# Slope tables written in parts, and five places moved in a planned order of work

### Which function is being tuned?

```python
# x (2, 2048) tokens, D = 256, 16 heads of 64, 2 null keys
h = take(table, x) + bias
a = layernorm(h)                                 # the attention's input
q = (layernorm(a) * norm_g + norm_b) @ Wq
k, v = split(a @ Wkv)
k, v = concat(null_k, k), concat(null_v, v)      # 2050 keys
q, k = l2norm(q) * q_scale, l2norm(k) * k_scale
sim = einsum(q, k) * 8 - slope[head] * abs(j - i)
attn = softmax(where(j > i, -max, sim))
h = h + (attn @ v) @ Wout
h = h + moe(layernorm(h))                        # top 2 of 8 experts, and a shared one
```

### What does the change do?

`tables` and `tables_k` are called once for each head of the pair, and `tables` once for each of its two tables, the right one (with the diagonal) and the left one. The right tables get a semaphore of their own; VectorE waits for each head's right table before it masks it, and for the left tables ahead of the first unit that reads them. In the plan, projections of all pairs but the first are laid 2.5 units sooner, the reciprocal and the DMA behind it 0.75 units sooner, maxima of those pairs 1.2 units later behind the turned halves, and the output projections of the last group of a pair 1.5 units later (not in the last pair).

```diff
+    FIRST_WIDE = min(n for n in range(UNITS) if not units[n][4])
...
-                halves[(t, g)] = s1 + 3.2
+                halves[(t, g)] = s1 + (3.2 if t == 0 else 4.4)
...
-            at(s0 + 3.15, "inv_l", t, ig)
-            at(s0 + 3.15 + 0.1, "spread_l", t, ig)
+            at(s0 + 2.4, "inv_l", t, ig)
+            at(s0 + 2.4 + 0.1, "spread_l", t, ig)
...
-                w0 = turn_of(max(sums_at[(t, ig)] + 11.4 + (3.5 if last else 0),
+                w0 = turn_of(max(sums_at[(t, ig)] + 11.4 + (3.5 if last else 1.5 if ig == NG - 1 else 0),
...
         attend(t, t0 + PAIR * t)
-        at(t0 + PAIR * t - 45.9 if t else -13.75, "tables", t)
-        at(t0 + PAIR * t - 45.0 if t else -11.0, "tables_k", t)
+        for hd in range(2):
+            at(t0 + PAIR * t - 45.9 if t else -13.75, "tables", t, hd, True)
+            at(t0 + PAIR * t - 43.5 + 2 * hd if t else -13.5, "tables", t, hd, False)
+            at(t0 + PAIR * t - 39.5 + 1.0 * hd if t else -11.0, "tables_k", t, hd)
     for t in range(1, PAIRS):
-        project(t, t0 + PAIR * t - 77.5, 5.0)
+        project(t, t0 + PAIR * t - 80.0, 5.0)
...
-            def tables(t):
+            def tables(t, hd, right):
...
-                need(act, a_read, 2 * UNITS * t)
-                for hd in range(2):
-                    hh = 2 * (t % NP) + hd
-                    slope = slopes[:, hh:hh + 1]
+                need(act, a_read, 2 * UNITS * t - (1 - hd if right else 0))
+                hh = 2 * (t % NP) + hd
+                slope = slopes[:, hh:hh + 1]
+                if right:
+                    nc.scalar.activation(tab_r[:, hd, :], pos[:, :], ACT.Identity, bias=back[:, hh:hh + 1], scale=slope).then_inc(tabr_ready, 1)
+                else:
                     nc.scalar.activation(tab_l[:, hd, :], pos[:, 0:512], ACT.Copy, scale=slope).then_inc(tab_ready, 1)
-                    nc.scalar.activation(tab_r[:, hd, :], pos[:, :], ACT.Identity, bias=back[:, hh:hh + 1], scale=slope).then_inc(tab_ready, 1)
...
                 if n == 0:
-                    dve.wait_ge(tab_ready, 4 * (t + 1))
                     need(dve, mk_ready, NG * t)
-                    for hd in range(2):
+                for hd in range(2):
+                    if n == 0:
+                        dve.wait_ge(tabr_ready, 2 * t + hd + 1)
                         link(nc.vector.tensor_tensor(tab_r[:, hd, WR - 128 - NN:], tab_r[:, hd, WR - 128 - NN:], mask_a[:, :], ALU.add))
-                for hd in range(2):
+                    if n == FIRST_WIDE:
+                        dve.wait_ge(tab_ready, 2 * t + hd + 1)
```

More of the change, by code:

```diff
@@ L553, in lm_tower_kernel @@
         tab_ready = sem("tab_ready")
+        tabr_ready = sem("tabr_ready")
         tabk_ready = sem("tabk_ready")
@@ L1031, in keep_l, with tables_k @@
                 nc.scalar.activation(rl[:, :], shared_of("sums", t, ig)[:, :], ACT.Copy).then_inc(l_read, 1)
-            def tables(t):
+            def tables(t, hd, right):
                 if t == 0:
                     act.wait_ge(c_pool, POOL_MASK[0])
-                need(act, a_read, 2 * UNITS * t)
-                for hd in range(2):
-                    hh = 2 * (t % NP) + hd
-                    slope = slopes[:, hh:hh + 1]
+                need(act, a_read, 2 * UNITS * t - (1 - hd if right else 0))
[4 more added lines that the diff above has]
+                else:
                     nc.scalar.activation(tab_l[:, hd, :], pos[:, 0:512], ACT.Copy, scale=slope).then_inc(tab_ready, 1)
-                    nc.scalar.activation(tab_r[:, hd, :], pos[:, :], ACT.Identity, bias=back[:, hh:hh + 1], scale=slope).then_inc(tab_ready, 1)
-            def tables_k(t):
+            def tables_k(t, hd):
                 if t == 0:
@@ L1046, in tables_k @@
                 need(act, aug_ready, NG * t)
-                for hd in range(2):
[L1048 to L1051, removed]
+                hh = 2 * (t % NP) + hd
+                slope = slopes[:, hh:hh + 1]
+                nc.scalar.activation(tab_k[:, hd, :, :], key0[:, :, :], ACT.Copy, scale=slope).then_inc(tabk_ready, 1)
+                nc.scalar.activation(tab_g[:, hd, :], group_pos[:, :], ACT.Copy, scale=slope).then_inc(tabk_ready, 1)
             def store_y(b, e):
```

### What does the profiler show before the change?

One profiled execution on the slowest core, in us unless ns is written; L12 is line 12 of the kernel. 1 busy time (PEld: TensorE's weight loads), 2 busy tenths in 40 slices (PEclk: granted clock), 3 DMA queues, 4 the chain that ended last, 5 costly groups with the idle time before them and its releaser, 6 DMA issues.

```text
span 2523.9 us, 48025 instructions
## 1 busy us (share of the span) xinstructions
PE 2303.4 (91%) x13545; PEld 1200.5 (48%) x13545; DVE 1789.2 (71%) x4950; ACT 1435.2 (57%) x3108; POOL 1550.0 (61%) x1614
## 2 busy tenths in 40 slices
PE   3689999999999999999999999999999999989898
PEld 3334444444444444444444444444444444448787
DVE  4677677776677779867677776767677769676545
ACT  4555565656565656656565656565656556435452
POOL 6365665666587757566566766665757576660725
PEclk9899999999999999999999999999999999989999
DMA  2000111111111001111111101010001000323654
GB/s 50 20 20 16 33 35 29 37 27 39 28 50 31 22 22 35 24 37 26 29 35 28 31 18 27 16 28 16 22 18 26 18 18 14 91 71 111 192 164 135
DMA packets 155915, 106.57 MB, mean 42 GB/s; under 512 B 63952, under 2 KB 139856, under 8 KB 155664
## 3 DMA queue, kind: packets, MB, share of 16 engines
q1 hardware_dynamic: 147984, 82.53, 12.7%
q0 software_dynamic: 7680, 20.98, 2.7%
HBM read 52.94 MB, written 33.29 MB: 34 GB/s over the span
## 4 chain that ended last, share of the span: by engine, by line
PE 51%; DVE 14%; issue 10%; POOL 8%; DMA 7%; ACT 5%; SPq 4%; POOLq 0%; ACTq 0%; DVEq 0%
PE ps L1610 13%; PE ps L1594 7%; PE ps L1595 5%; PE ps L1567 5%; DVE ps L1236 5%; PE ps L1539 4%; PE ps L1632 4%; PE ps L1536 3%; POOL rnorm L859 2%; POOL acc L878 2%; DMA rl<-l_row 2%; DVE tqk L1210 2%; DMA l_row<-l_col 2%; PE ps L1697 2%; PE ps L1683 2%
## 5 line engine op out<-in xcount | busy, mean ns | idle before, releaser
L878 POOL TENSOR_TENSOR acc<-acc,probs 128x512 f32<-128x512 f32 (+4 forms) x929 | 913.9, 984 | 358.8 <-ACT probs L1024 278.2
L1024 ACT ACTIVATE probs<-ps,btab 128x512 f32<-128x512 f32 (+4 forms) x1408 | 758.6, 586 | 600.6 <-PE ps L1595 347.8
L1236 DVE CUSTOM_DVE_ANT_0 ps<-ps,tab_l 128x512 f32<-128x512 f32 (+1 forms) x896 | 567.5, 674 | 289.5 <-PE ps L1567 286.7
L1610 PE MATMUL ps<-probs,arena 128*64 128x512 f32 (+4 forms) x2816 | 638.0, 525 | 22.3 <-DVE otf L1288 22.2
L1594 PE MATMUL ps<-arena 128*128 128x512 f16 (+4 forms) x1408 | 474.2, 339 | 20.1 <-ACT probs L1024 18.4
L1595 PE MATMUL ps<-arena 128*128 128x512 f16 (+9 forms) x1408 | 468.2, 335 | 0.0
L1594 PEld LDWEIGHTS ps<-arena 128*128 128x128 f16 (+1 forms) x1408 | 135.1, 96 | 529.9 <-issue 324.1
L1236 DVE CUSTOM_DVE_ANT_0 ps<-ps,tab_r 128x258 f32<-128x258 f32 (+2 forms) x512 | 208.1, 447 | 175.6 <-PE ps L1567 175.0
L1567 PE MATMUL ps<-arena 64*128 64x512 f16 (+4 forms) x1408 | 243.0, 339 | 91.7 <-DVE mx L1236 50.2
L1539 PE MATMUL ps<-wqkv,xT 128*128 128x256 f32 (+1 forms) x1088 | 286.6, 387 | 0.0
L859 POOL TENSOR_TENSOR rnorm<-nsq,minus_half 128x8 f32<-128x8 f32 x144 | 229.5, 1593 | 12.0
(11 more groups left out here) (182 smaller groups left out, 3150.5 us busy)
## 6 DMA issues: line engine op xcount, KB each, us to landing
arena<-arena SPq DMA_DIRECT2D x512, 32.0 KB, 1.9
rl<-l_row SPq DMA_DIRECT2D x128, 128.0 KB, 2.9
x_rows<-arena SPq DMA_DIRECT2D x78, 128.0 KB, 2.2
tqk<-x_rows SPq DMA_DIRECT2D x78, 128.0 KB, 2.4
y_rows<-arena SPq DMA_DIRECT2D x78, 128.0 KB, 1.7
wqkv<-in_Wkv SPq DMA_DIRECT2D x32, 128.0 KB, 2.7
arena<-in_w SPq DMA_DIRECT2D x16, 256.0 KB, 3.7
out<-h SPq DMA_DIRECT2D x8, 512.0 KB, 3.4
```

The source lines that it names most:

```text
L878: pool.tensor_tensor(a, probs[0:rows, (n - 2) % PB, 0:GW] if first else a, p, ALU.add).then_inc(sum_pool, 1)
L1024: nc.scalar.activation(probs[0:rows, n % PB, 0:w], bank(S0 + n % 2)[0:rows, 0:w], ACT.Exp, bias=btab[0:rows, hh, z:z + 1]).then_inc(exp_do ...
L1236: nc.vector.tensor_tensor_reduce(bank(A0 + hd)[:, 0:w], bank(A0 + hd)[:, 0:w], tab, 1.0, NEG, ALU.add, ALU.max, mx[:, hd, it, c:c + 1]).th ...
L1610: mm(bank(O0 + o % 2)[DH * hd:DH * hd + DH, c0:GW], vt[t % 2][0:rows, jt, hd, :], probs[0:rows, n % PB, 0:GW - c0], start=(jt == 0), stop= ...
```

### How fast was the old version?

| what | before |
|---|---|
| median of two runs | 2528.55 us (2526.62 to 2530.47) |
| profiled execution, its span | 2525.6 us, 2523.9 us |
| TensorE (PE) busy | 2303.4 us, 91% |
| VectorE (DVE) busy | 1789.2 us, 71% |
| GpSimd (POOL) busy | 1550.0 us, 61% |
| ScalarE (ACT) busy | 1435.2 us, 57% |
| TensorE busy, 1085 to 1222 us (one pair) | 130.64 of 137 us, granted clock 0.99 |
| VectorE, ScalarE, GpSimd busy there | 96.44, 82.72, 85.70 us |

### Faster or slower?

Change in run time: +2.6%.

The changed kernel takes 2593.09 us (median of two runs, 2592.29 to 2593.88) against 2528.55 us: the ratio is 1.0255, with an interval of 1.0211 to 1.0299. It is slower by 64.5 us, where 42 us less had been forecast.

The account below looks back on a forecast made before the run. TensorE was taken to bound the sixteen attention pairs, so only its waits could be won back: 13, 27 and 16 us, zero for the reciprocal, made 56 us; three quarters kept, 42 us, gave 2486 us, range 2460 to 2522.

Parts of the forecast that it names:

- The reciprocal lay on VectorE without idle time before it: Reciprocal on VectorE: laid 1.2 us sooner, it may just as well make VectorE wait for the column DMA; counted zero.
- 27 us from the sooner projections: TensorE's waits for the low-half DMA, 38.7 us: projections 2.5 units sooner give low halves 3.9 us more, winning 27 us.
- Waits for maxima stay.: TensorE's waits for row maxima, 50.2 us over the whole run, were claimed to stay, with no gain counted.
- 16 us from laying the last output projections later: TensorE's 14 waits for the divided output, 22.2 us: last output projections move 2.3 us later, winning 16 us.
- 13 us from the tables in parts: TensorE's waits for exponentials, 18.4 us: table parts of 0.8 us fit between exponentials on ScalarE, winning 13 us.
- The strongest way to the other side: Sooner projections and reciprocals collide with maxima on VectorE, giving 2555 us; slower by over 2% had chance 0.04.

### Why was the prediction wrong?

The prediction was 2486 us, with 2460 to 2522; measured were 2593.1 us. The change made the kernel slower by 64.5 us.

**The main cause** is the sooner reciprocal on top of the sooner projections. The sooner projections put the DMA issues of the low halves (the low fp16 halves of the next pair's queries and keys) ahead of the transfer of the sums (of a finished group's exponentials) on the DMA queue, so that in two of four groups of a pair the sums landed 4.1 to 4.2 us after ScalarE had copied them and not 2.65. The reciprocal, laid 0.75 units sooner, stood ahead of a row maximum on VectorE and waited for them, by up to 4.4 us. TensorE's next scores wait for that maximum. Undoing either half undoes most of the loss: with the reciprocal alone put back the kernel took 2542.4 us (50.7 less), with the issues of the low halves alone put behind the transfer 2546.0 us (47.1 less), and with projections and maxima put back 2519.9 us (73.2 less). The reciprocal sooner by itself, on the kernel before, cost nothing: 2521.5 us against 2527.7.

**"The reciprocal lay on VectorE without idle time before it", so moving it counted zero.** This is the step that failed first: with the other moves in place that term was a loss of 50.7 us. One row at which an instruction did not wait does not say how much sooner its input was there. The numbers were at hand in the kernel before: the column landed 2.65 us after the copy of the sums, and the reciprocal started 4.0 to 5.0 us after it (medians of the four groups), so 1.2 us sooner seemed to fit. What was not looked at is what stands next on either queue. 0.75 units took the reciprocal across a maximum, and the 2.5 units of the projections took the low halves across the transfer of the sums.

**27 us from the sooner projections.** TensorE's wait for the low halves, which they were to shorten, went even further than forecast, from 38.7 to 5.1 us, and the time did not follow. The same 2.5 units put the sums of squares, which wait for ScalarE, ahead of a maximum: VectorE waited 192.8 us there, and 61.1 us of TensorE's waits for maxima stand behind them. With the reciprocal put back, the waits for low halves, for the divided output and for exponentials together are 57.4 us below those before (79.3 to 21.9), the waits for maxima 59.3 us above (50.2 to 109.5), and TensorE is busy 17.6 us longer at a lower clock (0.975, not 0.984). The idle time is as before, and the longer busy time is what makes this kernel still 15 us slower.

**"Waits for maxima stay."** They went from 50.2 to 143.2 us. A wait by name of the releaser (VectorE's maximum) says who was late, not why; VectorE runs in order, and what it stood at was another wait. The Trainium skill, "PSUM — Partial Sum Buffer", section "Engine vs sequencer instructions", has the queues of ScalarE, VectorE and GpSimd as strictly first in, first out. The trace agrees: at 1426.43 us a reciprocal ended a wait of 3.72 us, and a maximum behind it on VectorE, whose scores had started at 1424.76 (0.39 us long), began only at 1427.44.

**16 us from laying the last output projections later**, against 22.2 us of waits for the divided output. The row was misread. The matmul that waited for the divided output is the one of probabilities and values, which needs its bank back; it is not the output projection. Nor did those projections move later: in the plan they came out 1.3 and 4.3 units sooner. The wait fell from 22.2 us to none in the changed kernel all the same, because the copies of the low halves went out of the way of the row that the division waits for: that row was back 6.31 us after the reciprocal and not 8.19 in the group that waits. With the projections, and with them the output projections, back at their old places the wait was 24.3 us.

**13 us from the tables in parts.** The wait did go: with projections put back and the tables in parts, that for exponentials fell from 18.4 to 1.1 us. The time fell by only 5.9 us there (2525.8 to 2519.9), and by as much (6.2 us) with the sooner reciprocal and no tables in parts, so the term was next to nothing and not 13 us. Waits for maxima and for the divided output were 12 us longer in the first of these two kernels than in the second (87.1 and 74.8 us). In the changed kernel 10.2 us of the wait stayed.

**The clock was not in the sum.** TensorE's busy time rose by 41.0 us, more than its idle time (27.4 us), for the same instructions. Between 150 and 2480 us, the granted clock stands at 0.5, the lower of its two levels (1.2 of 2.4 GHz), for 54.6 us in all in the kernel before and for 153.1 us in the changed one; with the reciprocal put back it is 95.6 us. As an estimate, half of the 98.5 us more is 49 us of lost work, enough for the 41.0 us.

**The strongest way to the other side** was named rightly, as sooner projections and reciprocals that collide with maxima on VectorE, but at 2555 us and with a chance of 0.04 for slower by over 2%. It missed the DMA queue and the clock.

What stays open: what the sooner projections cost by themselves. They took three waits away and brought others of the same size, behind the sums of squares. With the reciprocal put back and the sums of squares put behind the maximum as well, the kernel took 2550.8 us, not less than 2542.4, and with the reciprocal put back and projections 2.0 units sooner, most of them on the old side of the maxima, 2572.6 us. Each made waits of its own (43.0 us for exponentials in the first, 37.7 us for the divided output in the second), so the price of that crossing was not isolated.

### What carries over to other kernels?

Where every engine runs a planned order, moving a step by a fraction of a unit matters by what it crosses, on its engine and on the DMA queue. List, for each moved step, its new neighbours on every queue, and ask whether its input is there when its turn comes and who stands behind it; the length of the wait that it is to remove is only half of the sum. Make that list from the plan that comes out, not from the edit: here the output projections went the other way. When several steps move, their prices don't add: one that is free alone can be dear on top of another, so undo them one at a time and in the right pairs.

### What did the runs show of the hardware that was not expected?

A wait of TensorE could cost more than its length, by the clock: with the reciprocal alone put back, TensorE's idle time fell by 28.1 us, and its busy time, for the same instructions, by another 23.3 us. The total of idle time does not say how much: it was then as in the kernel before (219.8 and 220.5 us), and the lower level of the clock still stood for 95.6 us and not 54.6. Here are two stretches of the changed kernel (busy time and instructions of each engine, then the granted clock, DMA share and GB/s), around a wait of 1.64 us for a maximum that ended at 411.59 us:

```profile
core 0: us, PE busy (x) PEld busy (x) DVE busy (x) ACT busy (x) POOL busy (x), PEclk, DMA share, GB/s
...
408.00:412.00 4.00, 2.13 (x18) 0.97 (x18) 2.07 (x8) 1.81 (x6) 3.19 (x6) 1.00 0.09 10
412.00:416.00 4.00, 4.00 (x20) 2.45 (x17) 1.33 (x7) 0.31 (x2) 0.19 (x1) 0.58 0.11 34
```

TensorE was busy for 2.13 of 4 us in the first, at the full clock, and for all of the second, at a mean of 0.58. The lower level begins again near this place in several other pairs, 137 us apart. The Trainium skill, "TensorE: Matmul & The Clock Gate", section "A second HAM failure mode: psum-queue depth-cycling", tells of short idle times between groups of matmuls that send the clock back and forth between its levels. The trace is in line with it: this kernel, which waits on its banks for maxima 151 times and not 99, spends 153.1 us at the lower level and not 54.6. Which waits bring the level down is not shown: with the reciprocal put back and projections 2.0 units sooner it was 116.0 us with 83 such waits.

Also unexpected: with the reciprocal alone laid sooner on the kernel before, VectorE waited 80.4 us in all for the column of sums without a price (2521.5 us against 2527.7); in the changed kernel it waited 90.4 us, in fewer and longer waits, 54.5 us of it in the second group of a pair (15.0 us there in the other kernel), and putting the reciprocal back won 50.7 us. The total of an engine's waits says little; the place says it.
